# Gated cross-attention and quantised FFN on one core: the first FFN layer's scaled products stay in PSUM, the middle taps move to ScalarE, and every engine gets a new order

## The chip, the cores and the metric

One core of a Trainium2 chip runs the whole kernel. The metric is the device time in microseconds (us) of one launch, as the median of several runs.

## The reference

There are 32 batch rows of 256 tokens with 512 features. Each row goes through an attention block and a feed-forward block, each behind a tanh gate:

```python
x = x + tanh(g_xattn) * xattn(ctx, layernorm(x))
x = x + tanh(g_ffn) * ffn(layernorm(x))
...
h = bit_linear(x, w1)                  # int8-like activations, weights in {-1, 0, 1}; 512 -> 2048
h = depthwise_conv1d(h.T, conv_w, conv_b).T   # 3 taps along the tokens, zero padding, one filter a channel
h = silu(h)
return bit_linear(h, w2)               # 2048 -> 512
```

The attention has 8 heads of 64; its keys and values come from the context and the row itself (512 tokens), its queries from the row. `bit_linear` scales each token by 127 over its largest magnitude, rounds, multiplies, and scales back.

## The kernel before

Each of the five engines runs one instruction stream, and waits on semaphores. The streams are unrolled over 37 iterations `t`. One iteration holds one part of the work of each of up to six rows: row `t` is loaded, row `t-1` is normalised and transposed (`ctxT`, `xT`) and projected, row `t-2` runs attention (units `sim`, `scores_max`, `exp`, `probs_hi` or `probs_split`, `probs_lo` or `probs_lo_pool`, then `pv`), row `t-3` finishes attention and its residual, row `t-4` runs the first FFN layer, the convolution and silu, and row `t-5` the second FFN layer. An engine never overtakes itself: the function `iteration(t, par)` of each engine is a list that a planner has found, and that list alone sets the order of the work. In steady state one iteration takes as long as one row costs. "A row" below is a batch row, and "per row" is per iteration.

TensorE (PE) writes five rotating PSUM banks, `gen`. The table `USES` lists the 29 uses of an iteration (and one pad) in the order of TensorE; the n-th goes to bank n mod 5. Ahead of a use, TensorE waits until the use five places before has been read; the reader is the semaphore that the table names. PSUM also holds one score tile `sim_ps` (two banks) and `pv_ps`.

In the first FFN layer TensorE makes the products of 256 hidden channels in one bank (`f1`, j = 0 to 7). `dq1` holds each token's factor along the free axis. The names of the steps behind it, per j:

- `product` (VectorE, L1163): the bank times `dq1` into `u`, an SBUF ring of four with a zero column on either side. It frees the bank (`u_ready`).
- `middle_tap` (GpSimd, L1387): `y = u * w1 + bias`, for each of two channel tiles.
- `taps` (VectorE, L1169 and L1173): `y += u[left] * w0`, `y += u[right] * w2`, for each of the two tiles.
- `silu` (ScalarE, L860) on four tiles, then the largest magnitude (`channel_max`, L1182), a factor per token (`scale_rows`, L866), `hidden_scaled` on GpSimd (L1404) and the rounding `second_quant` on VectorE (L1154), whose result feeds `f2`.

The tiles `y`, `u`, `z`, `x1` and others are parts of one SBUF tensor, and so all are called `late` in the profile. L1099 is `probs_lo`, L1417 `probs_lo_pool`, L1084 `scores_max`, L1111 the low halves of k, q and v, L1200 `result`, L633 `f1`, L642 `f2`, L519 `sim`, L535 `pv`, and L470 to L472 the three passes of a split product: k, q, v and `wo` are groups of 12 such products into one bank, or 24 half as wide for q.

## Time and profile before

| | us |
|---|---|
| median of 3 runs | 2265.16 (2260.94 to 2267.36) |
| the profiled execution, its own time | 2272.29 |
| its span, first to last instruction | 2270.5 |
| VectorE busy | 2100.9 |
| TensorE busy | 2036.0 |
| ScalarE busy | 1647.2 |
| GpSimd busy | 1193.1 |

The span is the time between the first and the last instruction; the own time adds what lies around it. Busy is the time in which an engine has at least one instruction under way, so an instruction that starts before the last has ended is counted once. No engine is busy all the time, and shares of the whole span mix the filling of the pipeline, the steady state and its draining.

### The profile page before, as it was taken

Reading aid. Unit: us, or ns where it says so; the run is one execution under the profiler, and the core shown is the slowest. Engines: PE = TensorE matmul, PEld = TensorE weight load, DVE = VectorE, ACT = ScalarE, POOL = GpSimd, SP = SyncE. Lnnn points to the kernel's source line nnn. Section 1 sums busy time; section 2 is a strip of 40 time slices with the busy share of each in tenths; the row PEclk is TensorE's granted clock in tenths of the full one; section 3 lists DMA queues with packets and bytes.
Section 4 is the critical chain, followed back from the end, with each engine's and each line's share of the span. In section 5 each row is a group of like instructions: output and inputs, shape, how many; then the busy total and the mean of one; then the engine's idle time right before and its main releaser. Section 6 shows DMA issues by size and latency. Waiting matters only on the chain.

```text
span 2270.5 us, 42544 instructions
## 1 busy us (share of the span) xinstructions
PE 2036.0 (90%) x13896; PEld 1134.8 (50%) x13896; DVE 2100.9 (93%) x3603; ACT 1647.2 (73%) x3242; POOL 1193.1 (53%) x1256
## 2 busy tenths in 40 slices
PE   0889899999999999989999999998999999999755
PEld 0455455555555555555555555554555555555432
DVE  2688999999999999999999999999999999999986
ACT  2858687877777877767777877777787777787530
POOL 1324565555565545556565555564555556554354
PEclk9999999999999999999999999999999999999877
DMA  6436454455455535445554554455445545553420
GB/s 214 111 69 118 84 111 97 92 108 103 97 104 107 112 73 108 102 85 117 108 108 90 102 108 99 93 112 101 96 93 108 103 94 108 107 100 67 86 56 19
DMA packets 621752, 225.13 MB, mean 99 GB/s; under 512 B 584672, under 2 KB 584672, under 8 KB 621024
## 3 DMA queue, kind: packets, MB, share of 16 engines
q1 hardware_dynamic: 618928, 214.04, 46.7%
q10 hardware_dynamic: 2608, 8.39, 1.0%
q8 instruction: 114, 1.87, 0.3%
q14 instruction: 102, 0.84, 0.1%
HBM read 62.96 MB, written 16.78 MB: 35 GB/s over the span
## 4 chain that ended last, share of the span: by engine, by line
PE 61%; DVE 18%; issue 11%; ACT 6%; DMA 1%; SPq 1%; POOL 0%; DVEq 0%; POOLq 0%; ACTq 0%
PE gen L470 12%; PE gen L471 12%; PE gen L472 12%; PE gen L642 9%; PE pv_ps L535 5%; PE sim_ps L519 5%; PE gen L633 4%; DVE p_split L1099 4%; DVE late L1154 2%; DVE late L1163 2%; DVE k_l L1111 2%; ACT probs L782 2%; ACT xq L873 1%; ACT k_h L841 1%; PE gen L547 1%
## 5 line engine op out<-in xcount | busy, mean ns | idle before, releaser
L782 ACT ACTIVATE probs<-sim_ps,nmax 128x512 f32<-128x512 f32 x512 | 347.5, 685 | 194.5 <-DVE nmax L1084 127.0
L1387 POOL TENSOR_SCALAR late<-late,cw,cb 128x256 f32<-128x256 f32 x512 | 341.4, 678 | 205.7 <-issue 194.4
L1410 POOL TENSOR_TENSOR kvT_l<-zT,kvT_h 128x512 f16<-128x512 f32 x128 | 156.2, 1232 | 447.5 <-ACT kvT_h L835 447.5
L1404 POOL TENSOR_TENSOR late<-late,sc 128x1024 f32<-128x1024 f32 x128 | 334.0, 2631 | 71.2 <-ACT sc L866 71.2
L1084 DVE TENSOR_REDUCE nmax<-sim_ps 128x2 f32<-128x1024 f32 x256 | 311.1, 1215 | 44.1 <-PE sim_ps L519 42.4
L1099 DVE SCALAR_TENSOR_TENSOR p_split<-probs,rinv,p_split 128x512 f16<-128x512 f32 x320 | 307.3, 1002 | 2.2 <-ACT p_split L794 1.9
L1417 POOL TENSOR_TENSOR p_split<-probs,p_split 128x1024 f16<-128x1024 f32 x96 | 220.7, 2299 | 164.7 <-ACT p_split L806 164.3
L794 ACT ACTIVATE p_split<-probs,rinv 128x512 f16<-128x512 f32 x320 | 212.7, 714 | 103.6 <-DVE rinv L1091 103.4
L633 PE MATMUL gen<-xqT,wT 128*128 128x256 bf16 x2048 | 255.0, 276 | 24.1 <-DVE k_l L1111 16.2
L470 PE MATMUL gen<-wkv_h,kvT_h 128*128 128x512 f16 x512 | 214.3, 419 | 64.3 <-DVE late L1163 64.3
L642 PE MATMUL gen<-wT,late 128*128 128x512 bf16 x1024 | 253.2, 387 | 15.3 <-DVE late L1154 7.7
L633 PEld LDWEIGHTS gen<-xqT,wT 128*128 128x128 bf16 x2048 | 192.6, 99 | 95.4 <-issue 57.4
L1173 DVE SCALAR_TENSOR_TENSOR late<-late,cw 128x256 f32<-128x256 f32 x512 | 230.0, 491 | 0.0
L1169 DVE SCALAR_TENSOR_TENSOR late<-late,cw 128x256 f32<-128x256 f32 x512 | 228.7, 488 | 0.0
L470 PE MATMUL gen<-kvT_h,wkv_h 128*128 128x512 f16 x512 | 198.4, 387 | 19.6 <-DVE v_l L1111 18.2
L471 PE MATMUL gen<-wkv_l,kvT_h 128*128 128x512 f16 x512 | 213.7, 417 | 0.0
L472 PE MATMUL gen<-wkv_h,kvT_l 128*128 128x512 f16 x512 | 209.6, 409 | 0.0
L535 PE MATMUL pv_ps<-pT,v_h 128*64 128x256 f16 x2048 | 194.9, 278 | 5.2 <-DMA pT<-p_split 3.7
L471 PE MATMUL gen<-kvT_l,wkv_h 128*128 128x512 f16 x512 | 197.5, 386 | 0.0
L472 PE MATMUL gen<-kvT_h,wkv_l 128*128 128x512 f16 x512 | 197.4, 386 | 0.0
L1163 DVE TENSOR_TENSOR late<-gen,dq 128x512 f32<-128x512 f32 x256 | 173.3, 678 | 6.9 <-PE gen L633 6.7
L860 ACT ACTIVATE late<-late 128x1024 f32<-128x1024 f32 x128 | 148.3, 1159 | 40.7 <-DVE late L1173 34.5
(131 smaller groups left out, 4601.0 us busy)
## 6 DMA issues: line engine op xcount, KB each, us to landing
cin<-in_ctx SPq DMA_DIRECT2D x32, 512.0 KB, 5.0
xin<-in_x SPq DMA_DIRECT2D x32, 512.0 KB, 3.9
late<-in_x SPq DMA_DIRECT2D x32, 512.0 KB, 4.0
out<-late SPq DMA_DIRECT2D x64, 256.0 KB, 2.2
pT<-p_split SPq DMA_TRANSPOSE x512, 3.3
late<-in_L_ffn_w ACTq DMA_DIRECT2D x1, 4096.0 KB, 18.1
wT<-in_L_xattn_Wkv SPq DMA_DIRECT2D x1, 2048.0 KB, 16.5
late<-in_L_ffn_w ACTq DMA_DIRECT2D x1, 2048.0 KB, 10.0
```

Of the source, the lines that this page charges most:

```text
L470: nc.tensor.matmul(ps, lh, rh, start=(i == 0), stop=False)
L471: nc.tensor.matmul(ps, lh, rl, start=False, stop=False)
L472: mm = nc.tensor.matmul(ps, ll, rh, start=False, stop=(i == n - 1))
L535: mm = nc.tensor.matmul(pv_ps[DH * h:DH * h + DH, 0:S], vv[:, k, kt, c:c + DH], pT[:, pair % 2, hl, KT * h + kt, :], start=(kt == 0 and i ...
L633: mm = nc.tensor.matmul(bank("f1", j)[:, i * S:(i + 1) * S], w1T[:, d, c], xqT[:, d, :], start=(d == 0), stop=(d == DT - 1))
L642: mm = nc.tensor.matmul(bank("f2", j), hq[:, c // 2, j * P:(j + 1) * P, c % 2], w2T[:, c, :], start=(c == 0), stop=(c == CT - 1))
L782: nc.scalar.activation(probs[:, s % 2, h, :], sim_ps[:, s % SIMS, h, :], ACT.Exp, bias=nmax[:, s % 2, h:h + 1], scale=1.0, accum_out=psums ...
L1084: nc.vector.tensor_reduce(nmax[:, s % 2, :], sim_ps[:, s % SIMS, :, :], AX.X, ALU.max, negate=True).then_inc(sig.max_ready, 1)
L1099: lo = nc.vector.scalar_tensor_tensor(p_split[:, s % 2, 1, part], probs[:, s % 2, h, :], rinv[:, s % 2, h:h + 1], p_split[:, s % 2, 0, par ...
L1173: nc.vector.scalar_tensor_tensor(y[:, c, :], u[:, j % 4, c % 2, 2:S + 2], cw[:, c, 2:3], y[:, c, :], ALU.mult, ALU.add) \
L1387: nc.gpsimd.tensor_scalar(y[:, c, :], u[:, j % 4, c % 2, 1:S + 1], cw[:, c, 1:2], cb[:, c:c + 1], ALU.mult, ALU.add) \
L1404: nc.gpsimd.tensor_tensor(silus(i), silus(i), rows(), ALU.mult) \
```

## The change

The product now goes back into its own bank (`product_in_bank`), and `u`, its ring, its borders and its memset are gone. The middle tap reads the bank on ScalarE (`centre_tap`, an activation with a scale and a bias per partition). The outer taps read the bank on VectorE (`taps_from_bank`); they cover 255 columns, since the bank has no zero border. The bank is free for TensorE only when the last of the four outer taps is done (`conv_ready`, in place of `u_ready`). GpSimd has no tap left. The amount of other work is the same.

All five orders are new, and `USES` with them. `first_units`, `unit_rows`, `first_cast` and `quant_transpose` of a row come one iteration earlier, at its end; `ctx_norm` and the third product of k (`k(.., 2)`) too; `pv(.., 1)` comes one iteration later. On the SyncE queue the small constants are loaded behind the first context and x, not ahead of them.

```diff
+            ("ctxT", 0, 1, sig.zT_ready, 8, 2), ("ctxT", 1, 1, sig.zT_ready, 8, 4), ("v", 2, 2, sig.v_lo, KT, 3),
+            ("f1", 0, 4, sig.conv_ready, CT, 2), ("f1", 1, 4, sig.conv_ready, CT, 4), ("k", 3, 2, sig.k_lo, DT, 4),
+            ("q", 1, 2, sig.q_lo, 2, 2), ("f1", 2, 4, sig.conv_ready, CT, 6), ("v", 3, 2, sig.v_lo, KT, 4),
+            ("xT", 0, 1, sig.zT_ready, 8, 6), ("f1", 3, 4, sig.conv_ready, CT, 8), ("f2", 0, 5, sig.out_ready, TT, 1),
+            ("xT", 1, 1, sig.zT_ready, 8, 8), ("f1", 4, 4, sig.conv_ready, CT, 10), ("f1", 5, 4, sig.conv_ready, CT, 12),
+            ("f1", 6, 4, sig.conv_ready, CT, 14), ("f1", 7, 4, sig.conv_ready, CT, 16), ("f2", 1, 5, sig.out_ready, TT, 2),
+            ("wo", 0, 3, sig.x1_ready, TT, 1), ("v", 0, 1, sig.v_lo, KT, 1), ("wo", 1, 3, sig.x1_ready, TT, 2),
+            ("k", 0, 1, sig.k_lo, DT, 1), ("k", 1, 1, sig.k_lo, DT, 2), ("k", 2, 1, sig.k_lo, DT, 3),
+            ("amax", 0, 4, sig.am2_ready, 1, 1), ("v", 1, 1, sig.v_lo, KT, 2), ("s2", 0, 4, sig.sc2_ready, 1, 1),
+            ("d1", 0, 3, sig.dq1_ready, 1, 1), ("q", 0, 1, sig.q_lo, 2, 1), ("pad", 29, None, None, 0, 0),
...
                 if at(t, 0):
                     load_projection(0)
                 if at(t, 0):
-                    constants()
+                    load_projection(2)
+                if live(t, 3):
+                    transpose_hi(t - 3, 5)
+                if live(t, 0):
+                    load_ctx(t)
                 if at(t, 0):
-                    load_projection(2)
-                if live(t, 4):
-                    quant_transpose(t - 4)
-                if live(t, 3):
-                    transpose_hi(t - 3, 5)
+                    load_projection(1)
...
+            def centre_tap(b, j):
+                if due(4 * (b - 1) + min((j + 1) // 2, 3) + 1):
+                    act.wait_ge(sig.hq_ready, 4 * (b - 1) + min((j + 1) // 2, 3) + 1)
+                act.wait_ge(sig.u_ready, FCH * b + j + 1)
+                for c in (2 * j, 2 * j + 1):
+                    nc.scalar.activation(y[:, c, :], bank("f1", j)[:, c % 2 * S:(c % 2 + 1) * S], ACT.Identity,
+                                         bias=cb[:, c:c + 1], scale=cw[:, c, 1:2]).then_inc(sig.centre_done, 1)
...
-            def product(b, j):
+            def dq_rows():
+                return dq1[:, :].rearrange("p (o n) -> p o n", o=1).broadcast_to([P, 2, S])
+
+            def product_in_bank(b, j):
 
                 dve.wait_ge(sig.f1_psum, FCH * b + j + 1)
                 dve.wait_ge(sig.dq1_ready, b + 1)
-                if due(CT * b + 2 * j - 6):
-                    dve.wait_ge(sig.conv_ready, CT * b + 2 * j - 6)
-                nc.vector.tensor_tensor(u[:, j % 4, :, 1:S + 1], bank("f1", j).rearrange("p (c n) -> p c n", c=2),
-                                        dq1[:, :].rearrange("p (o n) -> p o n", o=1).broadcast_to([P, 2, S]), ALU.mult).then_inc(sig.u_ready, 1)
-
-            def taps(b, j):
-                dve.wait_ge(sig.tap1_done, CT * b + 2 * j + 2)
+                ps = bank("f1", j).rearrange("p (c n) -> p c n", c=2)
+                nc.vector.tensor_tensor(ps, ps, dq_rows(), ALU.mult).then_inc(sig.u_ready, 1)
+
+            def taps_from_bank(b, j):
+                ps = bank("f1", j).rearrange("p (c n) -> p c n", c=2)
+                dve.wait_ge(sig.centre_done, CT * b + 2 * j + 2)
                 for c in (2 * j, 2 * j + 1):
-                    nc.vector.scalar_tensor_tensor(y[:, c, :], u[:, j % 4, c % 2, 0:S], cw[:, c, 0:1], y[:, c, :], ALU.mult, ALU.add) \
+                    nc.vector.scalar_tensor_tensor(y[:, c, 1:S], ps[:, c % 2, 0:S - 1], cw[:, c, 0:1], y[:, c, 1:S], ALU.mult, ALU.add) \
                         .then_inc(sig.tap0_done, 1)
                 for c in (2 * j, 2 * j + 1):
                     dve.wait_ge(sig.tap0_done, CT * b + c + 1)
-                    nc.vector.scalar_tensor_tensor(y[:, c, :], u[:, j % 4, c % 2, 2:S + 2], cw[:, c, 2:3], y[:, c, :], ALU.mult, ALU.add) \
+                    nc.vector.scalar_tensor_tensor(y[:, c, 0:S - 1], ps[:, c % 2, 1:S], cw[:, c, 2:3], y[:, c, 0:S - 1], ALU.mult, ALU.add) \
                         .then_inc(sig.conv_ready, 1)
...
                     f1(t - 4, 3)
-                    f1(t - 4, 4)
...
-                    k(t - 2, 3)
                 if live(t, 5):
                     f2(t - 5, 0, 0)
                     f2(t - 5, 0, 1)
+                if live(t, 2):
+                    sim(t - 2, 2)
+                if live(t, 5):
                     f2(t - 5, 0, 2)
-                if live(t, 2):
-                    q(t - 2, 1)
-                if at(t, 2):
-                    mean(1)
-                if live(t, 2):
-                    sim(t - 2, 2)
+                    f2(t - 5, 0, 3)
+                if live(t, 1):
+                    xT(t - 1, 1)
+                if live(t, 4):
+                    f1(t - 4, 4)
+                if live(t, 3):
+                    pv(t - 3, 3, 1 - par)
+                if live(t, 4):
+                    f1(t - 4, 5)
+                if live(t, 2):
+                    sim(t - 2, 3)
                 if live(t, 4):
                     f1(t - 4, 6)
-                if live(t, 5):
-                    f2(t - 5, 0, 3)
-                if live(t, 2):
-                    v(t - 2, 3)
-                    sim(t - 2, 3)
-                if live(t, 3):
-                    pv(t - 3, 3, 1 - par)
-                if at(t, 3):
-                    weight_transposes(t, 16)
-                if live(t, 4):
                     f1(t - 4, 7)
                 if live(t, 5):
                     f2(t - 5, 1, 0)
-                if live(t, 1):
...
```

The last part is TensorE's order around `f1` with j = 3 to 7. By `USES`, `f1` with j = 6 takes the bank of j = 3.

The first place is the middle of an iteration on VectorE, where the product of j = 3 is made. Before, L1163 is the product (of j = 2, then 3), L1169 and L1173 are outer taps:

```order
L1163 TENSOR_TENSOR late<-gen,dq 128x2x256
L1091 RECIPROCAL rinv<-sums_sc 128x2
L1163 TENSOR_TENSOR late<-gen,dq 128x2x256
L1084 TENSOR_REDUCE nmax<-sim_ps 128x2
L1169 SCALAR_TENSOR_TENSOR late<-late,cw 128x256 x2
L1173 SCALAR_TENSOR_TENSOR late<-late,cw 128x256 x2
L1099 SCALAR_TENSOR_TENSOR p_split<-probs,rinv,p_split 128x512 x2
L1163 TENSOR_TENSOR late<-gen,dq 128x2x256
```

Now L1189 is the product of j = 3, L1195 and L1199 are outer taps of j = 2 and then 3, which read `gen`:

```order
L1189 TENSOR_TENSOR gen<-gen,dq 128x512
L1115 RECIPROCAL rinv<-sums_sc 128x2
L1178 TENSOR_SCALAR late<-late 128x1024
L1195 SCALAR_TENSOR_TENSOR late<-gen,cw,late 128x255 x2
L1199 SCALAR_TENSOR_TENSOR late<-gen,cw,late 128x255 x2
L1135 SCALAR_TENSOR_TENSOR v_l<-gen,v_h 128x512
L1108 TENSOR_REDUCE nmax<-sim_ps 128x2
L1195 SCALAR_TENSOR_TENSOR late<-gen,cw,late 128x255 x2
L1199 SCALAR_TENSOR_TENSOR late<-gen,cw,late 128x255 x2
```

Now the taps of j = 3 are done before the product of j = 4 is begun; before, four products were made ahead of the first taps. On ScalarE the centre taps (L861) stand between other work; here are those of j = 2 and 3:

```order
L861 ACTIVATE late<-gen,cb,cw 128x256 x2
L812 ACTIVATE oT_h<-pv_ps 128x256
L782 ACTIVATE probs,psums<-sim_ps,nmax 128x512 x2
L854 ACTIVATE v_h<-gen 128x512
L787 ACTIVATE sums_sc<-psums 128x2
L824 ACTIVATE zT<-gen,affine 128x256 x2
L861 ACTIVATE late<-gen,cb,cw 128x256 x2
L801 ACTIVATE probs<-probs,rinv 128x512 x2
L806 ACTIVATE p_split<-probs 128x1024
L782 ACTIVATE probs,psums<-sim_ps,nmax 128x512 x2
```

At this place of the iteration, between two exponentials (L782), ScalarE had before:

```order
L782 ACTIVATE probs,psums<-sim_ps,nmax 128x512 x2
L841 ACTIVATE k_h<-gen 128x512
L787 ACTIVATE sums_sc<-psums 128x2
L854 ACTIVATE v_h<-gen 128x512
L835 ACTIVATE kvT_h<-zT 128x2x256
L801 ACTIVATE probs<-probs,rinv 128x512 x2
L806 ACTIVATE p_split<-probs 128x1024
L782 ACTIVATE probs,psums<-sim_ps,nmax 128x512 x2
```

Two pairs of centre taps and the work that the new order puts between them now share this stretch.

The second place is the start of an iteration, where GpSimd works through `hidden_scaled`. GpSimd before (L1404 is `hidden_scaled`, L1417 `probs_lo_pool`, L1387 the middle tap):

```order
L1404 TENSOR_TENSOR late<-late,sc 128x2x2x256 x3
L1417 TENSOR_TENSOR p_split<-probs,p_split 128x1024
L1387 TENSOR_SCALAR late<-late,cw,cb 128x256 x2
L1404 TENSOR_TENSOR late<-late,sc 128x2x2x256
L1374 TENSOR_SCALAR xve<-xmv 128x2
L1375 TENSOR_SCALAR xng<-xmv 128x2
L1377 TENSOR_TENSOR xrs<-xve,halves 128x2
L1379 TENSOR_TENSOR xsh<-xng,xrs 128x2
L1387 TENSOR_SCALAR late<-late,cw,cb 128x256 x6
L1410 TENSOR_TENSOR kvT_l<-zT,kvT_h 128x2x256
```

and now (L1417 is `hidden_scaled`, L1430 `probs_lo_pool`):

```order
L1417 TENSOR_TENSOR late<-late,sc 128x2x2x256 x2
L1396 TENSOR_SCALAR xve<-xmv 128x2
L1397 TENSOR_SCALAR xng<-xmv 128x2
L1399 TENSOR_TENSOR xrs<-xve,halves 128x2
L1401 TENSOR_TENSOR xsh<-xng,xrs 128x2
L1430 TENSOR_TENSOR p_split<-probs,p_split 128x1024
L1417 TENSOR_TENSOR late<-late,sc 128x2x2x256 x2
L1423 TENSOR_TENSOR kvT_l<-zT,kvT_h 128x2x256 x2
```

VectorE there before (L1154 is `second_quant`, L1099 `probs_lo`):

```order
L1154 TENSOR_SCALAR late<-late 128x1024
L1091 RECIPROCAL rinv<-sums_sc 128x2
L1084 TENSOR_REDUCE nmax<-sim_ps 128x2
L1111 SCALAR_TENSOR_TENSOR k_l<-gen,k_h 128x512
L1099 SCALAR_TENSOR_TENSOR p_split<-probs,rinv,p_split 128x512 x2
L1163 TENSOR_TENSOR late<-gen,dq 128x2x256
L1111 SCALAR_TENSOR_TENSOR k_l<-gen,k_h 128x512
L1163 TENSOR_TENSOR late<-gen,dq 128x2x256
L1154 TENSOR_SCALAR late<-late 128x1024 x2
L1105 SCALAR_TENSOR_TENSOR oT_l<-pv_ps,oT_h 128x256
```

and now (L1178 is `second_quant`, L1123 `probs_lo`, L1189 the product):

```order
L1108 TENSOR_REDUCE nmax<-sim_ps 128x2
L1123 SCALAR_TENSOR_TENSOR p_split<-probs,rinv,p_split 128x512 x2
L1178 TENSOR_SCALAR late<-late 128x1024
L1189 TENSOR_TENSOR gen<-gen,dq 128x512 x2
L1178 TENSOR_SCALAR late<-late 128x1024
L1135 SCALAR_TENSOR_TENSOR v_l<-gen,v_h 128x512
L1108 TENSOR_REDUCE nmax<-sim_ps 128x2
```

The second and third rounding, which stood together, are now apart, the two first products stand between rounding 0 and 1, and the small chain of `x_deviation` stands between `hidden_scaled` 1 and 2.

## Rows read from the trace of the kernel before

**Rows 1.** The page: the span, and the busy time of each engine.

```profile
span 2270.5 us, 42544 instructions
...
PE 2036.0 (90%) x13896; PEld 1134.8 (50%) x13896; DVE 2100.9 (93%) x3603; ACT 1647.2 (73%) x3242; POOL 1193.1 (53%) x1256
```

**Rows 2.** Busy time by stretch: filling, one steady row, draining.

```profile
core 0: us, PE busy (x) PEld busy (x) DVE busy (x) ACT busy (x) POOL busy (x), PEclk, DMA share, GB/s
0.00:189.90 189.90, 124.21 (x808) 70.87 (x810) 112.08 (x169) 112.05 (x203) 46.20 (x57) 0.97 0.50 129
1036.77:1101.91 65.14, 62.30 (x435) 34.84 (x436) 63.22 (x114) 51.00 (x103) 36.88 (x39) 0.97 0.51 104
2209.30:2270.50 61.20, 30.99 (x132) 14.83 (x132) 42.02 (x58) 5.36 (x6) 27.73 (x22) 0.72 0.07 22
```

**Rows 3.** The copy of dq1, once a row: durations, first and last start.

```profile
L879 ACT ACTIVATE dq<-gen x32: 362/370/385, 189.9 to 2209.3; 128x256 f32<-128x256 f32 x32
```

**Rows 4.** Waits from 250 to 2000 us: total, times, longest.

```profile
DVE nmax L1084 <- PE sim_ps L519: 27.8, 29, 1.7
...
PE gen L470 <- DVE late L1163: 59.0, 27, 2.2
PE gen L633 <- DVE k_l L1111: 15.6, 27, 0.7
```

**Rows 5.** VectorE by line: duration in ns (least/median/most).

```profile
L1163 DVE TENSOR_TENSOR late<-gen,dq x256: 661/678/692, 195.3 to 2235.0; 128x512 f32<-128x512 f32 x128
L1200 DVE SCALAR_TENSOR_TENSOR late<-gen,d,late x64: 730/742/752, 285.0 to 2267.3; 128x512 f32<-128x512 f32 x64
L1099 DVE SCALAR_TENSOR_TENSOR p_split<-probs,rinv,p_split x320: 731/748/2623, 84.7 to 2174.2; 128x512 f16<-128x512 f32 x160
L1154 DVE TENSOR_SCALAR late<-late x128: 660/728/2890, 253.8 to 2259.0; 128x1024 bf16<-128x1024 f32 x128
```

**Rows 6.** VectorE in order of time within one steady row: start, us.

```profile
1044.51 3.63 DVE L1099 SCALAR_TENSOR_TENSOR p_split<-probs,rinv,p_split 128x512 f16<-128x512 f32 x2
...
1049.87 3.54 DVE L1154 TENSOR_SCALAR late<-late 128x1024 bf16<-128x1024 f32 x2
...
1061.02 1.22 DVE L1084 TENSOR_REDUCE nmax<-sim_ps 128x2 f32<-128x1024 f32 x1
1062.15 0.87 DVE L1169 SCALAR_TENSOR_TENSOR late<-late,cw 128x256 f32<-128x256 f32 x2
1062.94 0.88 DVE L1173 SCALAR_TENSOR_TENSOR late<-late,cw 128x256 f32<-128x256 f32 x2
...
1065.32 1.41 DVE L1099 SCALAR_TENSOR_TENSOR p_split<-probs,rinv,p_split 128x512 f16<-128x512 f32 x2
```

**Rows 7.** GpSimd in order of time, beside the first two of rows 6.

```profile
1045.45 2.15 POOL L1417 TENSOR_TENSOR p_split<-probs,p_split 128x1024 f16<-128x1024 f32 x1 [0.38 <-ACT p_split L806]
...
1050.02 2.84 POOL L1404 TENSOR_TENSOR late<-late,sc 128x1024 f32<-128x1024 f32 x1
```

**Rows 8.** Groups by line: busy us, mean ns, idle ahead of them.

```profile
L1387 POOL TENSOR_SCALAR late<-late,cw,cb 128x256 f32<-128x256 f32 x512 | 341.4, 678 | 205.7 <-issue 194.4 <-DVE late L1163 9.8 <-DVE late L1154 1.6
...
L824 ACT ACTIVATE zT<-gen,affine 128x256 f32<-128x256 f32 x256 | 129.4, 566 | 19.4 <-PE gen L547 19.3
```

**Rows 9.** The chain that ended last, its pieces on TensorE: start, us.

```profile
1004.96 0.75 PE sim_ps L519 x6
1005.71 0.98 PE gen L633 x8
1006.69 0.86 PE gen L642 x4
1007.55 0.22 PE gen L470
...
1010.90 1.43 PE pv_ps L535 x24
```

**Rows 10.** The start in order of time: SyncE's queue, then ScalarE.

```profile
28.02 0.51 SPq L366 DMA_DIRECT2D cin<-in_ctx  x1
...
47.05 1.91 ACT L824 ACTIVATE zT<-gen,affine 128x256 f32<-128x256 f32 x4
```

More of the change, by code:

```diff
@@ L1312, in iteration @@
                 if live(t, 2):
[L1313 to L1315 removed]
+                    scores_max(t - 2, 0)
+                if live(t, 0):
+                    ctx_moments(t)
+                if at(t, 0):
+                    constants()
+                if at(t, 2):
+                    add_magic(1)
+                if live(t, 3):
+                    out_lo(t - 3, 1)
+                    sums_inverse(t - 3, 7)
+                if live(t, 4):
+                    taps_from_bank(t - 4, 0)
+                    taps_from_bank(t - 4, 1)
```

509 lines of the change are left out of this document (242 added, 267 removed).

## The prediction

> **What bounds the kernel now.** I read the page first: VectorE is busy 93% of the span, TensorE 90% [rows 1]. Shares of the whole span mix filling and draining, so the next view is busy time by stretch. The copy of `dq1` happens once a row, first at 189.9 us and last at 2209.3 [rows 3]: 31 steps of 65.14 us. The span is then 189.9 + 31 x 65.14 + 61.2 [rows 2]. In one such step VectorE is busy 63.22 us, TensorE 62.30, ScalarE 51.00, GpSimd 36.88 [rows 2]. VectorE lacks only 1.9 us of being always busy, and the waits say on what: about once a row it waits for a score tile, 27.8 us in 1750 us, which is 1.0 a row [rows 4]. TensorE's 2.8 us of idle time are mainly waits for VectorE: 2.2 us a row for a product to free a bank (59.0 over 27 times) and 0.6 for a low half of k (15.6 over 27) [rows 4]. So VectorE sets the step, and TensorE stands 3 us behind it. A gain must make VectorE's list shorter, and it can't pass 62.3 us unless TensorE's own busy time falls; none of its instructions is removed.
>
> The reader should see one more thing, in order of time. Two instructions of `probs_lo` take 1.41 us alone, and 3.63 where GpSimd's `probs_lo_pool` runs beside them; two roundings take 3.54 beside `hidden_scaled` [rows 6, 7], though the median of one is 0.728 [rows 5], or some 1.4 for two. These two places cost 2.2 + 2.1 = 4.3 us in every step. VectorE's list without them would be 58.9.
>
> **The change part by part.**
>
> *GpSimd's middle taps.* 512 instructions, 341.4 us [rows 8], 10.7 a row, go. GpSimd had 28 us a row to spare, so this is worth nothing directly. It matters by what it frees: GpSimd's other work can start when its input is there.
>
> *Centre taps on ScalarE.* 16 a row. The nearest row is the affine copy out of PSUM with scale and bias per partition, the same size: 129.4 us for 256, 0.505 each [rows 8]. 16 x 0.505 = 8.1, so ScalarE goes from 51.0 to 59.1 us a row. It stays under both others; the cover is thin, though: of 14 us of slack 5 are left at a step of 64. Behind a centre tap that waits for its product, the exponentials are queued, and for them VectorE's next maximum and TensorE's next score tile.
>
> *The product into PSUM.* Eight a row, as before, 0.678 each [rows 5]. No row shows VectorE writing PSUM. Below, nothing excludes a small gain, but the same number of elements goes through; I take the old price. Above, I take the largest difference that rows 5 show between two such forms of 512 columns: 748 - 678 = 70 ns, or 0.6 us a row.
>
> *The outer taps out of PSUM.* 32 a row. Pairs start 0.79 us apart [rows 6]. The nearest form that reads PSUM, an SBUF tensor and a scalar per partition is `result`: 742 ns at 512 columns. The one with both tensors in SBUF has a median of 748 [rows 5]. So reading the bank costs nothing, within 6 ns, and I take the old price for all 32. If each cost the same 70 ns more, that would be 2.2 us a row. The bound below is 6 ns less each, 0.2 a row.
>
> What a row shows here and what the notes say differ. The Trainium skill, VectorE: DVE Perf Modes, section on the TRN2 errata, gives VectorE a fixed part of 58 cycles for SBUF to SBUF and 120 for PSUM to SBUF at 0.96 GHz. By that each outer tap would lose 65 ns, 2.1 us a row (an estimate from that page), and the step would be no shorter than before. The two medians above, 742 and 748, do not agree with it, and the sum goes by them.
>
> *Contention.* The taps on VectorE now read one SBUF tensor instead of two, and the middle taps are gone. Of the 4.3 us, what remains depends on which neighbours meet. In the new order rounding 0 and 1 stand apart with two products between them, and rounding 2 and 3 come far later than `hidden_scaled` 3. GpSimd has four multiplications at up to 2.84 and a `probs_lo_pool` at 2.15 [rows 7] close together, some 13 us, and inside these VectorE comes to `probs_lo` of unit 5 and to rounding 1. I take half of the 4.3 as gone, 2.1 (ends: 0 and 4.3).
>
> VectorE's list is then 63.2 - 2.1 = 61.1 us a row. That is below TensorE's 62.3, so TensorE is the next bound.
>
> *Banks.* A bank was free after the product, and is now free after the centre tap and four outer taps. Does TensorE wait? I compare, at two places, the time that VectorE needs from a product to the last outer tap with the time that TensorE takes to the use five places on. VectorE's instructions follow one another 0.08 us sooner than they last (two taps last 0.87, the next start 0.79 later [rows 6]). From `f1` j = 3 to j = 6: product 0.60, reciprocal 0.07, rounding 0.65, four taps 1.58, `v_l` 0.60 (an estimate, as the product), maximum 1.14, four taps 1.58: 6.2 us. TensorE meanwhile: four quarters of `f2` at 0.86, `sim` 0.75, `f1` 0.98, `pv` 1.43, `f1` 0.98, `sim` 0.75 [rows 9]: 8.3 us. Margin 2.1. From `f1` j = 2 to `xT(.., 1)`: product 0.60, maximum 1.14, rounding 0.65, two `probs_lo` of two instructions at 1.33, `q_l` 0.60, `out_lo` about 0.35, product 0.60, rounding 0.65, three small ones and four taps 1.7: 9.0. TensorE: `sim` 0.75, `pv` 1.43, one group of 12 at 0.22 each 2.6, `f1` 0.98, `f2` 3.44, `sim` 0.75 [rows 9]: 9.95. Margin 1.0. I found no place with a negative margin, so the waits of 2.2 us for products go, and no new one must come; 1.0 us is little, however.
>
> *The step.* With TensorE's 62.3 as the bound, a list in fixed order leaves some waits. VectorE as the bound has 1.9 us of them now. VectorE's 61.1 and ScalarE's 59.1 lie close below, which argues for as much again; the margins above and the waits removed argue for less. I take 1.7, between: 64.0 us a row, 1.14 less. Over 31 steps: -35 us.
>
> *Filling.* The queue of SyncE issues the first context at 28.02 us, behind the small constants; the first affine copy runs at 47.05 [rows 10]. Now the context goes ahead of them, by over 20 us. But the same copy needs the affine constants, which now stand behind 5 MB of other loads (by their shapes), and VectorE's first wait for them stands ahead of the statistics of x and the low halves of the weights. Gain and loss I can't price from rows; I take -2 us, between -10 and +8.
>
> *Draining* is the same chain: 61.2 us, with two centre taps of 0.5 us in place of two of 0.7.
>
> Sum, on the profiled execution's own 2272.3: -35 - 2 = 2235. The median of the runs shown is 7.1 lower than that execution, so the forecast for the median is 2228.
>
> **The rivals.**
>
> A, all three engines interlock well: contention almost gone, VectorE's list at 59 to 60, TensorE at 62.3 with 0.6 us of waits. Step 62.9, 31 x 2.24 = -69 us: 2194. For it: both of TensorE's steady waits have their cause removed. Against: three lists within 4 us of each other.
>
> B, VectorE isn't relieved: the 4.3 us of contention only move to other neighbours, and the step stays 65.1. With the filling: 2263, no change. For it: GpSimd's long multiplications now stand closer together, and `probs_lo` still meets them.
>
> C, slower: the bank held through the taps. At `xT(.., 1)` the margin is 1.0 us. If the centre tap on ScalarE, queued behind a pair of exponentials, a copy of v and an affine pair (the last alone 1.0 us by [rows 8]), comes later than that margin, VectorE stands before the outer taps, TensorE before the bank, and the score tile behind both is late. It decides from 1.0 us of delay on; with 3 us, 2 at each step remain beyond the margin, which puts the step at 64.0 + 2 = 66.0: 31 x 0.86 = +27 us, 2290.
>
> D, slower as well: reading and writing the bank costs more than SBUF, at the upper bound 40 x 0.07 = 2.8 us a row. VectorE's list is 63.9, with its 1.9 us of waits 65.8: +20, 2283. Against it stand the 742 and 748 ns of [rows 5]. The errata section of the Trainium skill's page VectorE: DVE Perf Modes speaks for it; with its 65 ns for the outer taps alone the list would be 63.2 and the time about that of before.
>
> **How the numbers follow.** The forecast, a step of 63.6 to 64.4, has 0.43, its own range 2215 to 2242; A 0.26; B 0.12; C 0.14; D 0.05. A measurement of this kernel tells about 0.3%, 7 us, from no change. Faster by more: 0.43 + 0.26 and 0.02 of the milder cases of B, 0.71; within: 0.11; slower: 0.18. The range must leave out no more than 2 in 10: from 2186, A with some more off the filling, to 2276, where only the fuller forms of C and D lie outside.
>
> **What the profile would show.** The copy of `dq1` gives the step again: 64.0 if I am right, 62.9 for A, 65.1 for B, 66 for C. Outer taps with a median near 480 ns, a product near 680: the prices hold; 550 or 750: D. `probs_lo` and the rounding with means still near 1002 and 1293: B. ScalarE at 59 a row; a wait of VectorE's outer tap for a centre tap, or of TensorE for an outer tap, beyond 1 us a row: C. The affine copy before or after 47 us decides the filling. I'd be wrong most easily in the waits of the step, 1.7 us, which no row gives: each 0.1 us there is 3 us in all.

## The result, and the profile after

The changed kernel takes 2142.56 us (median of 4 runs, 2142.2 to 2143.32), the kernel before 2263.18 beside it (2260.94 to 2267.36). The ratio is 0.9451, with an interval of 0.9427 to 0.9475: 121 us less, where 35 to 45 were forecast. The time lies below the predicted range. The profiled execution took 2142.2 us; that of the kernel before took 2272.29, 9 us above its median, so differences between the two profiles are a little larger than those between the medians.

The page and the steady row, as in [rows 1, 2]:

```profile
span 2140.4 us, 42472 instructions
...
PE 1991.0 (93%) x13834; PEld 1111.9 (52%) x13896; DVE 1920.4 (90%) x3602; ACT 1856.9 (87%) x3754; POOL 832.6 (39%) x744
```

```profile
1044.12:1105.30 61.18, 60.41 (x428) 33.86 (x428) 57.39 (x111) 57.26 (x117) 25.20 (x24) 1.00 0.55 106
```

The copy of `dq1` gives the step, as in [rows 3]:

```profile
L887 ACT ACTIVATE dq<-gen x32: 380/392/414, 184.1 to 2080.5; 128x256 f32<-128x256 f32 x32
```

31 steps of 61.17 us in the mean, 3.97 less than before: -123 us. The first copy comes 5.8 us sooner, and the end after the last one is 59.9 us for 61.2. So the gain is between the copies. In a window of this length TensorE is busy 60.41 of 61.18 us; VectorE has fallen from 63.22 to 57.39.

**What the mean step hides.** The mean takes in the first step and the last two, in which fewer rows are in work. From copy to copy, an ordinary row of before, a long one of before, and an ordinary row now:

```profile
448.68:513.52 64.84, 62.01 (x431) 34.67 (x431) 62.87 (x112) 50.72 (x103) 36.88 (x40) 0.97 0.51 103
772.91:844.15 71.24, 63.54 (x428) 35.01 (x429) 68.28 (x113) 51.25 (x102) 38.70 (x40) 0.95 0.47 94
```

```profile
367.65:429.30 61.65, 60.87 (x428) 34.06 (x430) 57.86 (x112) 57.28 (x119) 25.65 (x23) 1.00 0.51 108
```

The ordinary row falls by 3.2 us. The kernel before also has four rows of 70.0 to 71.4 us; the changed one has none above 63.3. In the long row shown, VectorE is busy 5.4 us more with the same work: one more pair of `probs_lo` takes 3.28 us beside `probs_lo_pool`, and two instructions on two columns each take 1.80 and 2.23 us beside `hidden_scaled`, for 0.17 and 0.21 in the row ahead of it. Of the 123 us, the 28 rows in the middle give 105, the first step 7, and the last two 11.

The waits from 250 to 2000 us, to be set against [rows 4]; the last two lines are those that a bank held too long would lengthen:

```profile
DVE late L1152 <- DMA out<-late: 67.7, 28, 3.5
...
PE gen L609 <- DVE k_l L1135: 10.5, 28, 0.5
...
PE gen L468 <- DVE k_l L1135: 5.4, 28, 0.2
PE gen L468 <- DVE late L1199: 4.0, 6, 1.2
...
DVE late L1195 <- ACT late L861: 0.2, 1, 0.2
```

TensorE's wait of 2.2 us a row for a product is gone. Those for `k_l` are not: they stand at other places, and come to 10.5 + 5.4 = 15.9 us, for 15.6 before. VectorE has a new one: 67.7 us in 28 rows, 2.4 a row, at L1152 (`residual`, the first residual of x1) for the store of an earlier row.

Groups by line (busy us, mean ns of one, idle ahead), which answer to [rows 5, 8]:

```profile
L861 ACT ACTIVATE late<-gen,cb,cw 128x256 f32<-128x256 f32 x512 | 265.6, 584 | 26.6 <-DVE gen L1189 22.6 <-DVE late L1178 3.9
L1123 DVE SCALAR_TENSOR_TENSOR p_split<-probs,rinv,p_split 128x512 f16<-128x512 f32 x320 | 224.9, 744 | 5.6 <-ACT p_split L794 5.6
L1199 DVE SCALAR_TENSOR_TENSOR late<-gen,cw,late 128x255 f32<-128x255 f32 x512 | 221.0, 473 | 0.0
L1195 DVE SCALAR_TENSOR_TENSOR late<-gen,cw,late 128x255 f32<-128x255 f32 x512 | 220.9, 473 | 0.5 <-ACT late L861 0.5
L1189 DVE TENSOR_TENSOR gen<-gen,dq 128x512 f32<-128x512 f32 x256 | 173.8, 691 | 21.1 <-PE gen L631 20.8
L1178 DVE TENSOR_SCALAR late<-late 128x1024 bf16<-128x1024 f32 x128 | 100.6, 788 | 6.4 <-POOL late L1417 6.4
```

Against the same groups of before, in us of the whole run: `probs_lo` 307.3 to 224.9, the rounding 162.9 to 100.6, the outer taps 458.7 to 441.9, two small instructions (the scale from `un`, a cast) 39.2 to 20.1, the product 173.3 to 173.8. Together -180, or 5.6 a row: VectorE did not lose instructions, it lost what they had waited inside themselves beside GpSimd.

The same place as in [rows 6, 7], VectorE and then GpSimd:

```profile
1053.86 1.41 DVE L1123 SCALAR_TENSOR_TENSOR p_split<-probs,rinv,p_split 128x512 f16<-128x512 f32 x2
1055.18 0.69 DVE L1178 TENSOR_SCALAR late<-late 128x1024 bf16<-128x1024 f32 x1
...
1057.77 0.68 DVE L1178 TENSOR_SCALAR late<-late 128x1024 bf16<-128x1024 f32 x1
```

```profile
1053.84 0.69 POOL L1399 TENSOR_TENSOR xrs<-xve,halves 128x2 f32<-128x2 f32 x1
...
1055.39 2.47 POOL L1430 TENSOR_TENSOR p_split<-probs,p_split 128x1024 f16<-128x1024 f32 x1
1057.82 5.26 POOL L1417 TENSOR_TENSOR late<-late,sc 128x1024 f32<-128x1024 f32 x2
```

Each rounding has begun when GpSimd's long instruction begins, 0.2 and 0.05 us ahead of it, and takes its 0.69 us. Before, the same kinds took 3.63 and 3.54 us for two.

**Where TensorE's 62.3 us came from.** TensorE in the kernel before, in order of time, and its windows of 1 us behind that wait (the third number from the end is the granted clock; 1.00 is 2.4 GHz, 0.50 is 1.2):

```profile
1054.49 0.58 PE L470 MATMUL gen<-wkv_h,kvT_h 128*128 128x512 f16 x1 [2.19 <-DVE late L1163]
1054.87 0.63 PE L471 MATMUL gen<-wkv_l,kvT_h 128*128 128x512 f16 x1
1055.29 0.63 PE L472 MATMUL gen<-wkv_h,kvT_l 128*128 128x512 f16 x1
```

```profile
1055.00:1056.00 1.00, 1.00 (x4) 0.31 (x3) 1.00 (x2) 0.79 (x2) 1.00 (x3) 0.50 0.91 356
1056.00:1057.00 1.00, 1.00 (x3) 0.29 (x2) 1.00 (x3) 0.83 (x3) 1.00 (x2) 0.50 1.05 371
```

Behind the 2.19 us wait the matmuls follow one another 0.42 us apart instead of 0.215. The three lines of this group total 637.6 us in the kernel before and 586.9 after: 1.6 us a row. The profile calls that time busy. It came with the wait, and it went with it.

### The profile page after: what moved, and what is told of

Its sections match the earlier page's. It is cut to its first block, busy times and chain, and to the rows that moved or that the text cites. A ratio compares the mean times of both kernels' runs of the same rounds, so it can differ in the third digit from the quotient of the medians.

```text
span 2140.4 us, 42472 instructions
## 1 busy us (share of the span) xinstructions
PE 1991.0 (93%) x13834; PEld 1111.9 (52%) x13896; DVE 1920.4 (90%) x3602; ACT 1856.9 (87%) x3754; POOL 832.6 (39%) x744
## 4 chain that ended last, share of the span: by engine, by line
PE 59%; DVE 25%; issue 6%; ACT 1%; DMA 1%; POOL 0%; DVEq 0%; POOLq 0%; SPq 0%; ACTq 0%
PE gen L468 10%; PE gen L631 9%; PE gen L469 9%; PE gen L470 9%; PE gen L640 9%; PE sim_ps L517 6%; PE pv_ps L533 6%; DVE nmax L1108 4%; DVE amaxc L1208 3%; DVE p_split L1123 3%; DVE k_l L1135 2%; PE gen L545 2%; DVE nst L1089 2%; DVE am L1161 2%; DVE late L1195 1%
## 5 line engine op out<-in xcount | busy, mean ns | idle before, releaser
L782 ACT ACTIVATE probs<-sim_ps,nmax 128x512 f32<-128x512 f32 x512 | 349.9, 695 | 97.2 <-DVE nmax L1108 84.9
L1430 POOL TENSOR_TENSOR p_split<-probs,p_split 128x1024 f16<-128x1024 f32 x96 | 218.4, 2275 | 430.6 <-ACT p_split L806 428.9
L1417 POOL TENSOR_TENSOR late<-late,sc 128x1024 f32<-128x1024 f32 x128 | 321.6, 2534 | 115.4 <-ACT sc L874 115.4
L861 ACT ACTIVATE late<-gen,cb,cw 128x256 f32<-128x256 f32 x512 | 265.6, 584 | 26.6 <-DVE gen L1189 22.6
L640 PE MATMUL gen<-wT,late 128*128 128x512 bf16 x962 | 228.9, 385 | 16.2 <-DVE late L1178 12.7
L1123 DVE SCALAR_TENSOR_TENSOR p_split<-probs,rinv,p_split 128x512 f16<-128x512 f32 x320 | 224.9, 744 | 5.6 <-ACT p_split L794 5.6
L1423 POOL TENSOR_TENSOR kvT_l<-zT,kvT_h 128x512 f16<-128x512 f32 x128 | 147.3, 1162 | 198.0 <-ACT kvT_h L835 198.0
L1195 DVE SCALAR_TENSOR_TENSOR late<-gen,cw,late 128x255 f32<-128x255 f32 x512 | 220.9, 473 | 0.5 <-ACT late L861 0.5
L1199 DVE SCALAR_TENSOR_TENSOR late<-gen,cw,late 128x255 f32<-128x255 f32 x512 | 221.0, 473 | 0.0
L468 PE MATMUL gen<-wkv_h,kvT_h 128*128 128x512 f16 x512 | 196.1, 383 | 1.0 <-ACT zT L824 1.0
L469 PE MATMUL gen<-wkv_l,kvT_h 128*128 128x512 f16 x512 | 195.5, 382 | 0.0
L470 PE MATMUL gen<-wkv_h,kvT_l 128*128 128x512 f16 x512 | 195.3, 381 | 0.0
L1189 DVE TENSOR_TENSOR gen<-gen,dq 128x512 f32<-128x512 f32 x256 | 173.8, 691 | 21.1 <-PE gen L631 20.8
```

What stands on the lines that cost most here:

```text
L468: nc.tensor.matmul(ps, lh, rh, start=(i == 0), stop=False)
L469: nc.tensor.matmul(ps, lh, rl, start=False, stop=False)
L470: mm = nc.tensor.matmul(ps, ll, rh, start=False, stop=(i == n - 1))
L640: mm = nc.tensor.matmul(bank("f2", j), hq[:, c // 2, j * P:(j + 1) * P, c % 2], w2T[:, c, :], start=(c == 0), stop=(c == CT - 1))
L782: nc.scalar.activation(probs[:, s % 2, h, :], sim_ps[:, s % SIMS, h, :], ACT.Exp, bias=nmax[:, s % 2, h:h + 1], scale=1.0, accum_out=psums ...
L861: nc.scalar.activation(y[:, c, :], bank("f1", j)[:, c % 2 * S:(c % 2 + 1) * S], ACT.Identity, bias=cb[:, c:c + 1], scale=cw[:, c, 1:2]).th ...
```

## The experiments

Names in the list: "before" is the old kernel, "after" the changed one. The step is the mean from the first to the last copy of `dq1` in one profiled execution, and the ordinary row is the most frequent distance of two copies in it. Executions of the old order differ by more than those of the changed one: the profiled ones of runs 1 to 4 and 12 took 2148.63, 2264.67, 2259.51, 2225.0 and 2284.89 us, up to 23 us off their medians.

**1. Old work, one move of order.** In the kernel before, roundings 1 and 2 stand behind the products 2 and 3 and the first maximum, instead of ahead of them:

```
-    second_quant(t - 5, 1)
-    second_quant(t - 5, 2)
     out_lo(t - 3, 1); product(t - 4, 2); sums_inverse(t - 3, 7)
     product(t - 4, 3); scores_max(t - 2, 0)
+    second_quant(t - 5, 1)
+    second_quant(t - 5, 2)
```

> The kernel before, with one move on VectorE: roundings 1 and 2 stand behind the products of j = 2 and 3 and the maximum of unit 0, and no longer meet the fourth hidden_scaled of GpSimd. Theory 1 (meetings with GpSimd and the stall of TensorE behind them): the two roundings take 1.4 us together instead of 3.5, the product of j = 2 is some 2 us earlier, TensorE's wait of 2.2 us for it and the stretch at half the granted clock behind it go. One meeting (probs_lo of unit 5, 2.2 us) stays: VectorE's list 61.1, the step 62 to 63 us instead of 65.14, the time 2165 to 2200. Theory 2 (the gain of the change lies in the work itself: products in PSUM, no tap on GpSimd): the step stays at 65, the time at 2255 to 2265.

2167.71 us (2148.63 to 2180.72), ratio 0.9583 (0.9525 to 0.9641): the time expected by theory 1. The profile is of the fastest of the four executions; in it the step is 61.11 (the copy from 192.1 to 2086.4), below the 62 to 63 expected. VectorE in order of time, and an ordinary row:

```profile
1052.87 3.64 DVE L1099 SCALAR_TENSOR_TENSOR p_split<-probs,rinv,p_split 128x512 f16<-128x512 f32 x2
...
1061.43 1.29 DVE L1154 TENSOR_SCALAR late<-late 128x1024 bf16<-128x1024 f32 x2
```

```profile
1051.04:1112.20 61.16, 60.40 (x431) 34.32 (x430) 60.24 (x112) 50.75 (x102) 38.50 (x40) 1.00 0.56 108
```

The pair of roundings takes 1.29 us, no longer 3.54; the pair of `probs_lo` still takes 3.64. The clock in an ordinary row is 1.00. With none of the change's work, the ordinary row is 61.16 us, 0.5 less than in the changed kernel. TensorE and VectorE are busy nearly alike in it, 60.40 and 60.24, and neither is the bound alone. Two rows of 66.9 and 67.4 us are left, and in the first of them VectorE's list has the same three long places as in the long row of before. By the medians the move is worth 90 us and the whole change 121. That the slower executions of this run have more such long rows fits, but they have no trace.

**2 and 3. The other contended pair later, alone and with the first move.** `probs_lo(t - 3, 5)` goes behind the products 0 and 1:

```
-    probs_lo(t - 3, 5)
     product(t - 4, 0); k_lo_(t - 2, 2); product(t - 4, 1)
+    probs_lo(t - 3, 5)
```

> The kernel before, with the other move alone: probs_lo of unit 5 stands behind the products of j = 0 and 1, so that it starts when probs_lo_pool of unit 6 is done on GpSimd. Theory 1: its pair takes 1.4 us instead of 3.6; the product of j = 2 comes up to 2 us earlier and TensorE's wait for it shrinks; step 62 to 63.5, time 2170 to 2210. If it only meets the next instruction of GpSimd, the time stays. Theory 2: no change, 2255 to 2265.

> The kernel before, with both moves on VectorE and nothing else. Theory 1: VectorE's list 58.9 us, TensorE's 60.3, the step 61 to 62 us, the time 2130 to 2165: the order of three pieces of VectorE's work gives most of what the whole change gave. Theory 2: the step stays at 65, the time at 2255 to 2265.

Alone 2254.74 us, ratio 0.9959 (0.993 to 0.9989), step 64.68; with the first move 2236.79, ratio 0.9882 (0.9856 to 0.9909), step 64.58 in the slowest of six executions. Theory 1 missed both, and the second together is worse than the first move by itself (2167.71). VectorE's own busy time falls in both (1617 of 1750 us in the third run). But in the third run, from 500 to 1500 us, VectorE stands before a product for the `f1` matmuls (24.1 us), ScalarE waits for `probs_lo` (60.6) and TensorE's score tiles wait for ScalarE (31.3). A list made shorter in the wrong place only moves the wait.

**4. Product 2 ahead of the roundings,** which stay contended:

```
+    product(t - 4, 2)
     second_quant(t - 5, 1)
     second_quant(t - 5, 2)
     out_lo(t - 3, 1)
-    product(t - 4, 2)
```

> The kernel before, with the product of j = 2 made ahead of roundings 1 and 2, which stay beside hidden_scaled. It takes away TensorE's stall and its stretch at half clock, and leaves the contention. If VectorE's list of 63.2 us alone set the step (my reading in the prediction), the step stays between 64.5 and 65.1, time 2245 to 2262, though TensorE's busy time falls from 62.3 to about 60.3. If TensorE's stall and clock closed the loop, the step falls to 63.2 to 63.8, time 2205 to 2225.

2218.03 us, ratio 0.9811 (0.9775 to 0.9847), step 63.61. The rounding group still costs 151.4 us (162.9 before), and TensorE's wait for the product falls from 59.0 to 13.2. An ordinary row:

```profile
1089.08:1151.73 62.65, 60.48 (x431) 34.36 (x431) 62.08 (x112) 50.66 (x103) 38.11 (x40) 1.00 0.56 106
```

It is 2.2 us shorter than that of before, though VectorE's list is only 0.8 shorter. So this wait and the clock behind it were worth up to 2.2 us of the ordinary row, and 1.3 us a step by the medians, since long rows are left (five of 67.8 to 70.3 us). What the first move gave beyond that came with the contention: 1.5 us of the ordinary row. The prediction had read that VectorE's list alone sets the step; this run speaks against it.

**5. The changed order with the ring back in SBUF,** the centre taps on ScalarE. The bank is still held as long as in the changed kernel:

```
-    nc.vector.tensor_tensor(ps, ps, dq_rows(), ALU.mult)
+    nc.vector.tensor_tensor(u[:, j % 4, :, 1:S + 1], ps, dq_rows(), ALU.mult)
     # centre tap; the outer taps read u[:, j % 4, c % 2, 0:S] and 2:S + 2
-    bank("f1", j)[:, c % 2 * S:(c % 2 + 1) * S], ACT.Identity
+    u[:, j % 4, c % 2, 1:S + 1], ACT.Identity
```

> The changed kernel with the products in the SBUF ring of before: VectorE writes u, ScalarE's centre taps and VectorE's outer taps read u, the outer taps with two SBUF tensors. The orders and the release of the banks stay as in the changed kernel. Theory 1 (the order gives the gain): between 2140 and 2160, the outer taps held up only where they meet GpSimd. Theory 2 (PSUM residence gives it): 2180 or more.

2299.27 us, ratio 1.0151 (1.0109 to 1.0193), step 66.17: theory 2 expected 2180 or more, and it is slower even than the kernel before. Groups by line, then one pair of taps and the GpSimd instruction beside it:

```profile
L1204 DVE SCALAR_TENSOR_TENSOR late<-late,cw 128x256 f32<-128x256 f32 x512 | 301.1, 627 | 0.0
L1200 DVE SCALAR_TENSOR_TENSOR late<-late,cw 128x256 f32<-128x256 f32 x512 | 286.6, 599 | 0.5 <-ACT late L864 0.5
```

```profile
1012.83 2.49 DVE L1200 SCALAR_TENSOR_TENSOR late<-late,cw 128x256 f32<-128x256 f32 x2
```

```profile
1012.52 2.13 POOL L1435 TENSOR_TENSOR p_split<-probs,p_split 128x1024 f16<-128x1024 f32 x1 [9.73 <-ACT p_split L809]
```

The taps cost 588 us instead of 442, 4.6 a row, and the step is 5.0 longer; the banks, which wait for the taps, now come free late, and TensorE waits 57.3 + 26.8 us for them from 250 to 2000 us. Pairs of taps with no GpSimd instruction beside them still take 0.87. In this order PSUM is not a cheaper place to read, it is a place beside which GpSimd does not matter.

**6. The changed order with all of the old work,** ring and middle taps on GpSimd too:

```
-    centre_tap(t - 4, j)
+    middle_tap(t - 4, j)
+    nc.gpsimd.tensor_scalar(y[:, c, :], u[:, j % 4, c % 2, 1:S + 1], cw[:, c, 1:2], cb[:, c:c + 1], ALU.mult, ALU.add)
```

> The changed kernel with the old work in the new order: products in the SBUF ring, middle taps on GpSimd (placed between its other work), ScalarE without centre taps. Theory 1: the new order's distances hold, with 10.7 us more on GpSimd that can meet probs_lo and the roundings: 2145 to 2190. Theory 2: most of the gain is lost, 2220 to 2260.

2357.48 us, ratio 1.0409 (1.0359 to 1.046), step 67.98, beyond what both theories expected. The outer taps take 714 and 616 ns. With the middle taps on GpSimd the step is 1.8 us longer than in the fifth run, though GpSimd has time to spare. GpSimd's list and VectorE's list of this version were not planned for each other, so the run speaks of the old work in this order only.

**7. A wait for TensorE in the changed kernel,** ahead of the fourth k:

```
+    pe.wait_ge(sig.ctx_moments, TT * (t + 1))
     k(t - 2, 3); q(t - 2, 1)
```

> The changed kernel with one wait more on TensorE: ahead of the fourth product of k in each iteration it waits for VectorE's statistics of the next context, which end some 3 us later than TensorE comes there. If a stall costs only its length, the step goes from 61.2 to about 64.2 (time 2235). If the granted clock falls behind a stall of this length, as behind the 2.2 us in the kernel before, where the next 12 products took 5 us instead of 2.6, it costs about 2 us more: step 66, time 2290, and the granted clock of a step is 0.95 to 0.97 instead of 1.00.

2261.64 us, ratio 0.9979 (0.9951 to 1.0008), step 64.71: 3.54 more for a wait of 2.9, between the 3.0 and the 4.8 that were expected. TensorE, and a window right behind it:

```profile
1053.61 0.61 PE L468 MATMUL gen<-kvT_h,wkv_h 128*128 128x512 f16 x1 [2.91 <-DVE cmv L1095]
1054.01 0.63 PE L469 MATMUL gen<-kvT_l,wkv_h 128*128 128x512 f16 x1
```

```profile
1055.00:1056.00 1.00, 1.00 (x4) 0.31 (x3) 1.00 (x4) 0.45 (x2) 0.00 (x0) 0.50 0.00 0
```

The picture of the kernel before, made again in the changed one: matmuls 0.42 us apart at 0.50. But not behind every wait. A row with the full clock and one without:

```profile
910.36:975.00 64.64, 60.94 (x428) 34.05 (x430) 58.50 (x112) 57.67 (x118) 25.65 (x23) 1.00 0.51 103
1039.63:1107.12 67.49, 63.81 (x428) 34.81 (x430) 58.51 (x112) 57.67 (x119) 25.66 (x23) 0.95 0.51 98
```

27 rows have the wait. In 15 of them the clock is 1.00 and the row takes 64.5 to 65.7 us; in 8 it is 0.97 (66.0 to 67.3), and in 4 it is 0.95 (67.5 to 68.4). So the stall by itself costs its length, and the half clock 1.4 to 3.7 us more where it comes, all of which the profile shows as busy time of TensorE (60.94 against 63.81). What decides in which rows it comes, the traces do not show.

**8. Rounding 1 put where GpSimd is busy,** in the changed kernel:

```
-    second_quant(t - 5, 1)
     v_lo_(t - 2, 2, par); scores_max(t - 2, 0)
+    second_quant(t - 5, 1)
```

> The changed kernel with rounding 1 moved on VectorE behind the maximum of unit 0, where hidden_scaled 2 and 3 run on GpSimd. If an instruction of VectorE with two SBUF reads waits until the instruction of GpSimd is done, this one rounding lasts 1.2 to 3.2 us instead of 0.7. VectorE has 3.8 us of idle time a row, so the whole should move by less than 10 us: 2140 to 2152. If it came to more, VectorE has less room than its idle time says.

2213.94 us, ratio 0.9774 (0.9734 to 0.9814), step 63.43, 2.26 more. VectorE, then GpSimd:

```profile
1029.45 2.64 DVE L1178 TENSOR_SCALAR late<-late 128x1024 bf16<-128x1024 f32 x1
```

```profile
1026.78 4.76 POOL L1417 TENSOR_TENSOR late<-late,sc 128x1024 f32<-128x1024 f32 x2
```

The rounding ends at 1032.09, 0.55 us after GpSimd's pair at 1031.54. At most 10 us had been expected, since VectorE had 3.8 us of idle time in the row; it is 71 us. One such meeting costs 1.8 us of VectorE's list, and the step pays all of it and more: TensorE then waits for `q_l` (24.9 us from 500 to 1500) and ScalarE's centre taps for the rounding (21.9).

**9. The new wait for the store taken out.** In the changed kernel `result` stands ahead of the taps of `f1` j = 6 and the first `residual` behind those of j = 7:

```
+    result(t - 5, 1, 1 - par)
     taps_from_bank(t - 4, 6)
-    result(t - 5, 1, 1 - par)
     sums_inverse(t - 2, 3)
-    residual(t - 3, 0, 1 - par)
     taps_from_bank(t - 4, 7)
+    residual(t - 3, 0, 1 - par)
```

> The changed kernel with the result of the second token tile ahead of the taps of j = 6, and the first residual behind the taps of j = 7, so that the residual no longer waits 2.4 us a row for the store of x1. VectorE's idle time falls by 2 us a row. If TensorE, busy 60.4 of 61.2 us, is the bound, the time falls by at most 0.8 us a row and probably not at all: 2120 to 2143. If VectorE's wait still sat on the loop, it falls by 20 us or more.

2098.65 us (2097.8 to 2099.97), ratio 0.9277 (0.9239 to 0.9314), step 59.76. With TensorE busy 60.4 of 61.2 us, at most 0.8 us a row and probably nothing had been expected; it is 1.4. **10.** Of these edits, `residual` alone:

> The changed kernel with one of the two edits of the version with a step of 59.76: the first residual behind the last outer taps instead of ahead of them, result where it was. Theory: VectorE's wait for the store of the row before, 2.4 us a row, shrinks by the 1.6 us of the four outer taps that now run ahead of it; what is left is 0.8 us a row. If every microsecond of that wait sits on the loop, the step goes from 61.17 to 60.4 to 59.9, 2100 to 2120 us. Rival: the gain of that version came from result standing earlier, which lets the store start earlier, and the residual alone gives at most 0.3 us a step: 2130 to 2143 us.

2101.0 us (2098.24 to 2101.32), ratio 0.927 (0.9254 to 0.9285), step 59.86, as theory 1 expected. An ordinary row and the wait of this run:

```profile
1150.60:1211.03 60.43, 60.34 (x431) 34.21 (x432) 58.29 (x112) 57.37 (x118) 25.63 (x23) 1.00 0.55 110
```

```profile
DVE late L1152 <- DMA out<-late: 12.7, 28, 1.4
```

TensorE is busy 60.34 of 60.43 us at full clock. That is what its instructions take when it hardly waits; the mean step is smaller only through the first and the last steps. In the changed kernel the same matmuls show as 60.87 us, at full clock too, so even there the busy time was no floor. A likely reason, not shown by itself: a matmul of 512 columns is recorded for 0.38 us and the next starts 0.22 later, so a stop of under 0.16 us leaves no gap. The two versions differ by 2 us; they beat the changed kernel by 42 and 44 us. In the changed kernel L1152 started like this:

```profile
1092.00 0.75 DVE L1152 SCALAR_TENSOR_TENSOR late<-gen,gx,late 128x512 f32<-128x512 f32 x1 [2.33 <-DMA out<-late]
```

Behind it stood the outer taps, and behind these a score maximum.

**11. The constants first on SyncE's queue,** as before, in the changed kernel (`constants()` ahead of the other loads):

> The changed kernel with the small constants back ahead of the first context on SyncE's queue, as before. The filling up to the first copy of dq1 was 189.9 us and is 184.1 in the changed kernel. If the queue's order gave this, the time rises by 3 to 8 us, to 2146 to 2151; if it came from the other orders, it stays at 2142 to 2144.

2145.38 us (2141.97 to 2145.99) against 2142.56, not told apart by so few runs; in the trace the first affine copy starts at 43.19 instead of 38.04 (47.05 before) and the first copy of `dq1` at 188.2 instead of 184.1. So of the filling's 5.8 us, some 4 are this order; the time itself, between the two answers expected, does not settle it.

**12. GpSimd's side moved as well in the old work:** the first run's order, and `probs_lo_pool(t - 3, 6)` behind the first middle taps:

```
-    probs_lo_pool(t - 3, 6)
     middle_tap(t - 4, 0)
+    probs_lo_pool(t - 3, 6)
```

> The kernel before with the roundings 1 and 2 behind the last product and score maximum of their group (as in the run that moved them alone: step 61.11, VectorE busy 60.0 of it, two instructions of probs_lo still 3.64 us beside GpSimd's probs_lo_pool), and now probs_lo_pool of unit 6 behind the first pair of middle taps on GpSimd too. No instruction is added or removed. Theory: a VectorE instruction with two SBUF operands is held until the end of a GpSimd instruction that it meets; with probs_lo_pool 6 out of the way the two instructions of probs_lo take 1.4 us again, VectorE's list is 57.8, and the kernel is bound by TensorE at 59.7 to 60.3: 2105 to 2125 us, under the changed kernel. Rival: the middle taps wait for product 0, which stands behind these same instructions, so probs_lo_pool 6 and with it a pv group come some 4 us later, and TensorE waits there: 2150 to 2200 us, no better than the move of the roundings alone.

2277.18 us, ratio 1.0058 (1.0031 to 1.0084), step 65.5: both numbers expected were missed, on the slow side. VectorE, GpSimd, TensorE:

```profile
1049.96 1.41 DVE L1099 SCALAR_TENSOR_TENSOR p_split<-probs,rinv,p_split 128x512 f16<-128x512 f32 x2
...
1057.18 2.23 DVE L1154 TENSOR_SCALAR late<-late 128x1024 bf16<-128x1024 f32 x2
```

```profile
1055.84 2.42 POOL L1404 TENSOR_TENSOR late<-late,sc 128x1024 f32<-128x1024 f32 x1
```

```profile
1042.80 0.58 PE L470 MATMUL gen<-kvT_h,wkv_h 128*128 128x512 f16 x1 [3.81 <-DVE v_l L1111]
```

The `probs_lo` pair is free of GpSimd now, as expected, and the roundings meet another `hidden_scaled` in turn. TensorE waits 3.8 us for a `v_l` in 25 rows (in 4 before), with a first matmul of 0.58 us behind it. Whether the old work could be ordered below 61.1 is left open by this.

## Why the prediction was wrong

**The floor (this failed, and it is most of the miss).** The prediction said that a gain "can't pass 62.3 us unless TensorE's own busy time falls; none of its instructions is removed". Its busy time fell without that. Of the 62.30 us, 1.6 were matmuls at half clock right behind the 2.2 us wait for a product, which the change was itself expected to remove. The seventh run makes such a stretch again from a wait alone, the fourth takes it away with the wait (62.01 us busy in an ordinary row of before, 60.48 there), and the tenth shows the row that TensorE needs: 60.3 us. The number was read from one view, the busy time; the granted clock in windows behind the wait, in the same trace, would have shown it. The average of 0.97 stands in [rows 2] and was not followed up. With 60.7 in place of 62.3 the forecast's own 1.7 of waits gives a step of 62.4; of the other 1.2 us, 0.9 are waits and 0.3 more of the same busy time.

**The step itself** was taken as one steady row of 65.14 us. It is a mean of ordinary rows of 64.8, four long ones of 70.0 to 71.4, and the ends. The long rows, together 23 us over four ordinary ones, went too, and the prediction had no term for them.

**The waits: 1.7 us were put, 0.8 came** (61.18 less 60.41). Measured against the 60.34 us of the tenth run, an ordinary row of 61.65 holds 1.3 us of them, so this term was off by less than it looks. VectorE at 57.4 leaves more room than the 61.1 of the forecast, which argues for it and is not shown. No margin turned negative: TensorE waited for outer taps 4.0 us in 1750. On the loop there was one wait that the prediction did not look for, the `residual` on the store: worth 1.3 us of the step (61.17 to 59.86). "VectorE sets the step", the prediction's reading of the kernel before, was half of it: the fourth run shortened the ordinary row by 2.2 us with VectorE's list 0.8 shorter.

**Contention: 2.1 of 4.3 us were taken as gone, all went.** The means of `probs_lo` and the rounding fell to 744 and 788 ns, 4.5 us a row for both, and 0.6 more in two small instructions. I had looked which neighbours stood close in the lists, and halved for lack of more. The timeline of the changed kernel shows why none is left: GpSimd's `x_deviation` chain now stands where `probs_lo` 5 is, and the roundings begin ahead of the long instructions.

The Trainium skill, SBUF — State Buffer, section on the two separate sides, states it as an exclusive lock: a VectorE instruction with two SBUF inputs, or in a two-port mode, and a GpSimd instruction block each other whole, in order of start. The runs agree: held instructions end 0.55 us (rounding, eighth run) and 0.67 us (second tap, fifth run) after the end of GpSimd's, and a rounding that begins 0.05 us ahead of one is not held. By that rule a tap that reads PSUM and one SBUF tensor takes no part in it, and the fifth run gives the price of taking part, 599 and 627 ns for 473 in the mean.

**VectorE's list** was 61.1 by the forecast, 57.4 by the trace: 2.4 more of contention (4.5 gone for 2.1), 0.6 in the small instructions, 0.5 from the taps, and 0.2 by which the one row shown differs from the mean.

**The prices** held: product 691 ns for 678, outer taps 473 for 480 (before 488 and 491 in the mean, with a little contention in them). Rival D needed 550, and the estimate from the errata section of VectorE: DVE Perf Modes in the Trainium skill, 65 ns more for each outer tap, is not borne out. **ScalarE** came to 57.3 a row for 59.1; its centre taps took 584 ns in the mean, start to start 519, for 505. The removal of the middle taps was called worth nothing directly; between the fifth and the sixth run the step is 1.8 us longer with them on GpSimd, with more of VectorE's taps held.

**Banks:** as said, no new wait beyond 0.1 us a row; C did not come. **Filling:** -5.8 for -2, within its ends; the affine copy came at 38.04, and 4 us of it is the place of the constants. **Draining:** -1.3 for nothing. Of the rivals A was nearest by mechanism (contention gone, 0.6 of waits) and carried the same floor: with 60.7 in it it would have given 61.3. That this is near the measured 61.17 is partly luck, as it is a sum for an ordinary row, which takes 61.65.

**What the change's gain is made of** does not add up from parts. One move of order in the old work gives an ordinary row as short (61.16 for 61.65, first run) and three quarters of the gain by the medians, 90 of 121 us; there long rows stay, and the executions spread over 32 us for 1 in the changed kernel. The new order without the new work is slower than before (runs five and six). The new work in the old order was not tried, since it would never end: `ctxT(.., 1)` would wait on TensorE for the bank of `f1` j = 1, whose taps on VectorE stand behind a maximum that needs a score tile behind `ctxT`. What the work adds is room: with it and one more move the ordinary row is 60.4 us, TensorE's own time, which nothing tried with the old work reached.

## What to carry to other kernels

Before TensorE's busy time is used as a floor, look at the granted clock behind its longest waits: what ran at half clock there goes with the wait. Before a mean step is used as the steady row, list the steps one by one. Where VectorE and GpSimd work side by side, list which VectorE instructions read two SBUF tensors or round out of SBUF to bf16, and when GpSimd's long instructions begin; an operand in PSUM takes an instruction out of that, and one move in the order can be worth as much as a change of the work. Idle time of an engine is not slack: 2.4 us of wait on an engine with 3.8 idle cost 1.3 us of the step, since what stood behind it was wanted.
